# Local transformer: entry norm on the unshifted residual, the exact residual by GpSimd, fewer table loads, and a result normed and stored in two parts

### Which function is being tuned?

```python
def _layernorm(x): # over the last axis, 128 wide, eps 1e-5
...
for i in range(6):
    x = attn_layer(shift_tokens(x), Wqkv[i], q_scale[i], k_scale[i], Wo[i]) + x   # 16 heads of 64, windows of 32
    x = ffn_layer(shift_tokens(x), ln_g[i], ln_b[i], W1[i], b1[i], W2[i], b2[i]) + x
...
x = x + _layernorm(_L3_attn_ref(_layernorm(x), ...))
x = x + _layernorm(_L3_ffn_ref(_layernorm(x), ...))   # _L3_ffn_ref is the local transformer
```

### Which lines change?

VectorE picks the three tiles from the unshifted `x1` straight into `z` and norms them there (a constant of a row does not change its layer norm). GpSimd does the subtraction of the row constants and the pick into `xw`, in four and three operations, ahead of the work it has in the local transformer. ScalarE's loads of the logarithm and exponential table before turn 0 and in turns 0 to 2 are left out; the Gelu table is first loaded in turn 2. In the last turn VectorE takes the statistics of the result's first two tiles before it adds the last tile; these two are normed, added and stored apart from the third.

```diff
--- before.py
+++ after.py
@@ -254,16 +254,24 @@
         for i, pair in enumerate(HALVES):
             dve.wait_ge(sems.rstd_ready, t0 + i + 1)
             add_normed(core, dve, result.tile, pair)
-        for t in range(TILES):
-            dve.tensor_scalar(core.x[:, t], core.x1[:, t], core.shift[:, t:t + 1], None, ALU.subtract)
+        pick(dve, core.z[:], core.x1).then_inc(sems.picked, 1)
         dve.drain()
-        pick(dve, core.xw[:], core.x)
-        dve.drain()
-        row_statistics(core, dve, lambda t: core.xw[:, t], range(WORK), sems.var_ready)
+        row_statistics(core, dve, lambda t: core.z[:, t], range(WORK), sems.var_ready)
         dve.wait_ge(sems.rstd_ready, t0 + 3)
         for u in range(WORK):
-            last = dve.tensor_scalar(core.z[:, u], core.xw[:, u], core.mv[:, u, 0:1], core.rstd[:, u:u + 1], ALU.subtract, ALU.mult)
+            last = dve.tensor_scalar(core.z[:, u], core.z[:, u], core.mv[:, u, 0:1], core.rstd[:, u:u + 1], ALU.subtract, ALU.mult)
         last.then_inc(sems.zn_ready, 1)
+
+    @block.gpsimd
+    def _(pool):
+        pool.wait_ge(sems.picked, 1)
+        for t in range(TILES):
+            pool.tensor_scalar(core.x[:, t], core.x1[:, t], core.shift[:, t:t + 1], None, ALU.subtract)
+        pool.drain()
+        pool.tensor_tensor(core.xw[:], core.x[:, 0:WORK], core.t.pick[:, 0:1].unsqueeze(2).broadcast_to([P, WORK, D]), ALU.mult)
+        pool.tensor_tensor(core.y[:, 0:WORK], core.x[:, 1:1 + WORK], core.t.pick[:, 1:2].unsqueeze(2).broadcast_to([P, WORK, D]), ALU.mult)
+        pool.drain()
+        pool.tensor_tensor(core.xw[:], core.xw[:], core.y[:, 0:WORK], ALU.add).then_inc(sems.xw_ready, 1)
 
     @block.tensor
     def _(pe):
@@ -295,24 +303,28 @@
     @block.vector
     def _(dve):
         dve.drain()
-        row_statistics(core, dve, lambda t: core.z[:, t], range(WORK), sems.var_ready)
-        dve.wait_ge(sems.rstd_ready, t0 + 1)
-        for u in range(WORK):
-            dve.tensor_scalar(core.z[:, u], core.z[:, u], core.mv[:, u, 0:1], core.rstd[:, u:u + 1], ALU.subtract, ALU.mult)
-        dve.drain()
-        dve.tensor_tensor(core.z[:], core.z[:], core.xw[:], ALU.add).then_inc(sems.z_ready, 1)
+        dve.wait_ge(sems.xw_ready, 1)
+        row_statistics(core, dve, lambda t: core.z[:, t], (WORK - 1,), sems.var_ready)
+        for i, (a, b) in enumerate(((0, WORK - 1), (WORK - 1, WORK))):
+            dve.wait_ge(sems.rstd_ready, t0 + i + 1)
+            for u in range(a, b):
+                dve.tensor_scalar(core.z[:, u], core.z[:, u], core.mv[:, u, 0:1], core.rstd[:, u:u + 1], ALU.subtract, ALU.mult)
+            dve.drain()
+            dve.tensor_tensor(core.z[:, a:b], core.z[:, a:b], core.xw[:, a:b], ALU.add).then_inc(sems.z_ready, 1)
 
     @block.scalar
     def _(act):
         act.preload_act_table_set(LN_EXP)
-        act.wait_ge(sems.var_ready, t0 + 1)
-        inverse_deviation(core, act, range(WORK)).then_inc(sems.rstd_ready, 1)
+        for i, tiles in enumerate((range(WORK - 1), range(WORK - 1, WORK))):
+            act.wait_ge(sems.var_ready, t0 + i + 1)
+            inverse_deviation(core, act, tiles).then_inc(sems.rstd_ready, 1)
 
     @block.sync
     def _(sync):
-        sync.wait_ge(sems.z_ready, 1)
-        sync.dma_start(out, core.z[:].rearrange("p t d -> p (t d)")).then_inc(sems.stored, 16)
-        sync.wait_ge(sems.stored, 16)
+        for i, (a, b) in enumerate(((0, WORK - 1), (WORK - 1, WORK))):
+            sync.wait_ge(sems.z_ready, i + 1)
+            sync.dma_start(out[:, a * D:b * D], core.z[:, a:b].rearrange("p t d -> p (t d)")).then_inc(sems.stored, 16)
+        sync.wait_ge(sems.stored, 32)
 
 
 def inverse_sqrt(act, dst, src, logs, scale=1.0):
@@ -2041,12 +2053,12 @@
                 for c in range(CH):
                     act.activation(gl[:, c], ps[:, 7, c * P:(c + 1) * P], ACT.Gelu, bias=cols[:, 3 + c, l:l + 1]).then_inc(S.gelu_ready, 1)
 
-            act.preload_act_table_set(LN_EXP)
             act.wait_ge(w.loaded, 16)
             for n in range(STEPS + 2):
                 take_values(n - 1, 1)
-
-                act.preload_act_table_set(LN_EXP)
+                if exists(n - 3):
+
+                    act.preload_act_table_set(LN_EXP)
                 inverse_norms(n - 1, 1)
                 take_x(n)
                 squares(n, 0)
@@ -2182,6 +2194,9 @@
             dve.wait_ge(w.loaded, 16)
             for n in range(STEPS + 3):
                 sum_squares(n - 1, 1)
+                if n == STEPS + 2:
+                    dve.drain()
+                    row_statistics(core, dve, lambda t: z[:, t], range(WORK - 1), core.norm.var_ready)
                 add_ffn(n - 3)
                 invert_sums(n - 2)
                 take_outputs(n - 2)
@@ -2252,6 +2267,7 @@
         core.norm.var_ready, core.norm.rstd_ready, core.norm.xn_ready = sem("norm_var_ready"), sem("norm_rstd_ready"), sem("norm_xn_ready")
         core.norm.turned, core.norm.z_ready, core.norm.stored = sem("norm_turned"), sem("norm_z_ready"), sem("norm_stored")
         core.norm.x_ready, core.norm.xnT_ready, core.norm.zn_ready = sem("norm_x_ready"), sem("norm_xnT_ready"), sem("norm_zn_ready")
+        core.norm.picked, core.norm.xw_ready = sem("norm_picked"), sem("norm_xw_ready")
         core.constants_set = sem("constants_set")
         core.x_loaded = sem("x_loaded")
         core.tables_loaded = [sem(f"tables{n}_loaded") for n in range(2)]
```

### What did one profiled run look like?

One profiled execution on the slowest core, in us unless ns is written; L12 is line 12 of the kernel. 1 busy time (PEld: TensorE's weight loads), 2 busy tenths in 40 slices (PEclk: granted clock), 3 DMA queues, 4 the chain that ended last, 5 costly groups with the idle time before them and its releaser, 6 DMA issues.

```text
span 749.1 us, 19757 instructions; the slowest of 8 cores (740.2 to 749.1 us)
## 1 busy us (share of the span) xinstructions
PE 657.4 (88%) x8224; PEld 428.1 (57%) x8224; DVE 495.5 (66%) x1072; ACT 376.6 (50%) x714; POOL 211.2 (28%) x196
## 2 busy tenths in 40 slices
PE   6878787999889969888789989999999899999975
PEld 3344444788746634444236666676666666666663
DVE  4555454656554565645558878888888788888843
ACT  4654344444242223334345666666666566666643
POOL 3101111000010041000445445445445445544410
PEclk9999898999989986988989999999999999999999
DMA  3004242000030020000001212322322222311010
GB/s 80 2 2 154 94 170 103 2 1 2 1 126 1 1 88 1 1 1 1 1 22 31 62 52 59 90 73 72 91 72 72 60 75 62 90 41 33 24 32 11
DMA packets 12760, 36.59 MB, mean 49 GB/s; under 512 B 2432, under 2 KB 2944, under 8 KB 12288
## 3 DMA queue, kind: packets, MB, share of 16 engines
q1 hardware_dynamic: 12672, 35.34, 16.0%
HBM read 26.48 MB, written 0.20 MB: 36 GB/s over the span
## 4 chain that ended last, share of the span: by engine, by line
PE 49%; ACT 15%; DVE 14%; issue 14%; DVEq 5%; POOL 2%; POOLq 1%; ACTq 1%
PE ps L1747 7%; PE ps L1847 5%; PE ps L1115 4%; DVEq L2073 2%; PE ps L1757 2%; ACT L2049 2%; PE ps L1835 2%; DVE lt_ss L2074 2%; PE ps L1125 2%; PE ps L929 2%; PE ps L1372 2%; ACT lt_pr L2003 2%; PE ps L1770 1%; PE ps L884 1%; ACT L2037 1%
## 5 line engine op out<-in xcount | busy, mean ns | idle before, releaser
L1693 POOL TENSOR_TENSOR lt_qb<-lt_qa,lt_qb 128x1024 f32<-128x1024 f32 x36 | 85.1, 2365 | 144.2 <-DVE lt_qb L2092 144.2
L196 POOL TENSOR_SCALAR x<-x,shift 128x128 f32<-128x128 f32 x24 | 14.8, 632 | 230.6 <-DVE mv L127 230.6
L1747 PE MATMUL ps<-w_layer,lt_xT 128*128 128x512 f32 x144 | 75.4, 630 | 4.6 <-ACT lt_xT L1954 2.3
L1698 POOL TENSOR_TENSOR lt_rot<-lt_qb,lt_rr 128x1024 f32<-128x1024 f32 x36 | 68.4, 1901 | 38.2 <-ACT lt_rr L321 38.2
L2089 DVE TENSOR_TENSOR lt_qa<-ps,lt_rope 128x1024 f32<-128x1024 f32 x36 | 43.9, 1220 | 37.1 <-ACT lt_sq L1961 37.1
L1961 ACT ACTIVATE lt_sq<-ps 128x1024 f32<-128x1024 f32 x36 | 36.9, 1024 | 50.8 <-PE ps L1747 50.8
L118 PE MATMUL ps<-xnT,tables 128*128 128x512 f32 (+2 forms) x116 | 55.7, 601 | 6.2 <-DVE mv L127 6.2
L2092 DVE TENSOR_TENSOR lt_qb<-ps,lt_rope 128x512 f32<-128x512 f32 x72 | 46.0, 680 | 0.0
L2072 DVE TENSOR_REDUCE lt_ss<-lt_sq 128x16 f32<-128x1024 f32 x36 | 43.5, 1208 | 0.0
L1757 PEld LDWEIGHTS ps<-tables,lt_rot 128*128 128x128 f32 x288 | 33.0, 140 | 14.4 <-POOL lt_rot L1698 13.2
L1757 PE MATMUL ps<-tables,lt_rot 128*128 128x128 f32 x288 | 37.4, 273 | 3.8 <-POOL lt_rot L1698 3.8
(11 more groups left out here) (294 smaller groups left out, 1490.3 us busy)
## 6 DMA issues: line engine op xcount, KB each, us to landing
w_layer<-in_layers SPq DMA_DIRECT2D x18, 512.0 KB, 4.5
lt_vals<-lt_vals SPq DMA_DIRECT2D x36, 128.0 KB, 2.4
lt_vals<-lt_vals SPq DMA_DIRECT2D x60, 64.0 KB, 2.4
w_layer<-in_layers SPq DMA_DIRECT2D x6, 576.0 KB, 4.4
w_sublayer<-in_weights SPq DMA_DIRECT2D x1, 3076.0 KB, 12.7
w_sublayer<-in_weights SPq DMA_DIRECT2D x1, 2560.0 KB, 10.0
w_layer<-in_layers SPq DMA_DIRECT2D x6, 384.0 KB, 3.4
tables<-in_tables SPq DMA_DIRECT2D x1, 1777.5 KB, 7.8
```

Of the source, the lines that this page charges most:

```text
L1693: pool.tensor_tensor(qb[:, c], qa[:, c], qb[:, c], ALU.add)
L1698: pool.tensor_tensor(rot[:, c].rearrange(heads, c=HD), qb[:, c].rearrange(heads, c=HD), rr[:, c].unsqueeze(2).broadcast_to([P, HEADS, HD]) ...
L1747: last = pe.matmul(ps[:, a, :], turned_input(n), weights(n).qkv[:, a * BANK:(a + 1) * BANK], start=True, stop=True)
```

### What were the times without the change?

| what | us |
|---|---|
| median of 3 runs | 750.01 |
| the profiled execution | 750.65 |
| its span, slowest core (core 1); all cores | 749.1; 740.2 to 749.1 |
| TensorE busy in the span | 657.4 (88%) |
| row constants (`shift`) there; `z` normed | 352.19; 356.97 |
| pick of 3 tiles by VectorE, two operations | 0.42 and 0.62 |
| first table load after the norm (L2044); next (L2049) | 356.10 to 357.38; 357.38 to 358.66 |
| first rotary tables there (POOL) | 360.42 |
| squares of the first queries, ScalarE | 361.30 to 362.32 |
| key sums of step 0 end on VectorE; ScalarE takes them | 376.58; 377.31 |
| key sums of step 1 end on VectorE; ScalarE takes them | 397.11; 398.11 |
| last gate products on VectorE (L2166) end; last tile of `z` there | 742.57; 743.88 |
| last table load (L307) ends | 743.41 |
| ScalarE's root for the result's three tiles (L134, L136) | 745.08 to 745.64 |
| result's norm (L301); adding `xw` (L303) | 745.68 to 746.54; 746.61 to 747.17 |
| store issued | 747.19 |

### Faster or slower?

About level: a run takes 0.45% less time than it did.

The changed kernel took 749.01 us, the median of 20 runs; the kernel before took 752.6 us in the 20 runs that count beside it (750.01 in the first three of them). The ratio is 0.9955, with a 95% interval of 0.9936 to 0.9974: of 750 us, 3.4 us less (2.0 to 4.8). The ratio and its interval leave disturbed executions out, and the two medians do not (without them they are about 748.1 and 750.9).

What follows compares the result with a forecast made beforehand. The prediction took the change to act at the two ends of the last sublayer, where TensorE waits for a serial chain. Its terms, 0.5 + 0.7 + 1.0 + 1.0 = 3.2 us saved, gave 746.8 us, range 744.6 to 748.9.

Steps and rivals of the forecast that it cites:

- The entry: Start of the last sublayer: first products start at 362.0 instead of 362.52, held by GpSimd's tables; 0.5 us kept of 2.2.
- The load of turn 1: Turn 1: without the 1.28 us load ScalarE waits only for VectorE's key sums, 376.62 for 377.31; 0.7 us earlier.
- The load of turn 2: Turn 2: without the 1.28 us load ScalarE waits only for VectorE's key sums, 397.13 for 398.11; 1.0 us earlier.
- The end: End of the last sublayer: two of three statistics fit before the last tile, store earlier and a third as large; 1.0 us.
- The sum: Whole kernel: entry 0.5, turn 1 0.7, turn 2 1.0 and end 1.0 make 3.2 us.
- The way to the other side: Entry and turn 1: GpSimd some 3 us longer, TensorE's clock falls earlier in the longer wait; near 752 us; slower: 0.05.
- The range: Whole kernel's time: 744.6 to 748.9 us around the predicted 746.8.

### Why the prediction got the mechanism of the ends right, and the time and one of its steps wrong

The main cause: of the change's parts, the table loads and the end carry the gain, and TensorE's clock in turn 1 takes part of it back. With the loads left out alone, the last tile of `z` came 3.1 us sooner (388.12 for 391.21, median of eight cores, from the last row constants) and the kernel took 0.996 of the time before. With the loads kept and the rest of the change made, it came 0.5 us sooner (by the mean of the cores, not at all). The end in two parts, from the start of the last tile's sum, took 1.37 us less in every kernel that had it (4.17 for 5.54). By the medians those three add up to 4.9 us; the whole change gave 2.1 by the medians and 2.7 by the means of one execution, and 3.4 us (2.0 to 4.8) by the timed ratio.

Where the rest went, by the medians up to the second step's query products: leaving out the loads alone brought them 2.7 us forward, the rest of the change alone 0.4, both together none (30.98 us after the row constants for 30.81). Of the 3.3 us lost, 1.2 are lost at the first step's products. GpSimd's exact residual stands ahead of the first rotary tables, so the products start at 9.93 us with or without the loads, while in the kernel before, where no residual delays the tables, leaving out the loads brought 1.2 us there. The other 2.1 are lost between the first and the second step's products, which lie 21.05 us apart, and 18.99 with the loads alone left out, and there the cause is TensorE's clock: its work ahead of the rotated queries was early by 2 us, the queries by 0.4 only, and in the 4.30 us between (2.69 before) the granted clock went from 1.00 to 0.50. With four more pairs of filler products on TensorE in that wait (products that only keep it busy), and nothing else changed, the transposes behind the wait took 1.09 us instead of 1.97, the stretch 18.80 us, and the end came 3.2 us sooner (391.5 for 394.7; 2.5 by the mean). With the residual moved to turn 18 instead, the first products started at 8.17 us and the end came at 391.4. These are events of one execution of each kernel; the timed ratios, 0.9955 for the change, 0.9941 with more filler and 0.9951 with the residual late, overlap in their intervals and do not rank the three.

Step by step, by the means of the eight cores where the cores differ:

- The entry, put at 0.5 us because GpSimd's residual would hold the rotary tables back: 0.4 measured (first query products at 9.93 for 10.33). The forecast of what would end the wait was right: the products were released by GpSimd's tables, which ended 9.85 us after the row constants, 9.8 by the forecast's sum. The seven operations took from 352.71 to 358.16, 5.45 us, against 5.2 summed up.
- The load of turn 1, put at 0.7 us because ScalarE would take the key sums that much sooner and the next projections follow: this is the step that failed. It held the key sums and TensorE's pace fixed, and took the shift of ScalarE's wait for a shift of TensorE's start. ScalarE did take the key sums 0.04 us after they ended, but with the transposes ahead of them slower they ended at 24.84 us after the row constants for 24.38, so ScalarE took them only 0.24 us sooner, the entry's 0.4 included (24.88 for 25.12). From the first to the second step's query products it took 21.1 us on five cores and 19.0 on three, for 20.46 before: 0.2 us sooner in the mean. The transposes took 1.97 us on all cores, for 1.09 on seven of eight before, and on five of them the next projection stayed at 1.2 GHz as well (3.4 us; 1.98 on the other three).
- The load of turn 2, put at 1.0 us in the same way: 0.96 measured (18.18 us from the second to the third step's products for 19.14).
- The end, put at 1.0 us for norming and storing two tiles ahead of the third: right in kind, too small. From the start of the last sum of `z` to the end of the result's last sum it took 2.54 us for 3.58; from there to the span's end 1.63 for 1.96. It put 0.1 us on the smaller last store, which gave 0.33, and 0.9 on the rest, which gave 1.04; together 1.4.
- The sum: the four measured terms make 2.9 us, and 0.2 went again between the third step's query products and the last tile (341.37 us for 341.15 in the mean), which leaves the 2.7 of the means. That the forecast 3.2 us lies so near the timed 3.4 is in part luck: turn 1 gave 0.5 us less than put down, the end 0.4 more.
- The way to the other side: it feared GpSimd 3 us longer and a clock that falls earlier. The first did not come; VectorE's norm beside GpSimd's work took 1.01 us for 0.86. The second did, after a wait only 1.6 us longer, and it had no term in the sum. Nor was the clock of the kernel before at half all the way from 372 to 381, as it said: in three windows of 3 us from 371.19 on it was granted 0.57, 0.86 and 0.71.
- The range, 744.6 to 748.9, missed 749.01 by 0.1 us though the forecast change, 3.2 us, is close to the measured 3.4: it took the time before as fixed at 750.01, the median of three runs, and the same kernel had a median of 752.6 in all 20. A sum of a few us on a kernel whose executions differ by several needs that spread in its range.

The eight transposes of 128 columns in fp32 took 1.97 us at a granted clock of 0.50 and 1.09 at 1.00; most of them start 0.213 us apart in the one case and 0.109 in the other, a factor of 1.95. The Trainium skill, TensorE: Matmul & The Clock Gate, section "Wait — 56ns, not 53.3ns?", gives back-to-back products of 128 columns every 106.7 ns on the cold array and every 55.6 on the warm one, a factor of 1.9. The trace agrees with the factor; the times here are twice the page's.

After the change, VectorE's operation on the 16 key sums of the first step (375.02, 1.25 us) ended 0.02 us after GpSimd's sum of 1024 columns (373.90 and 2.35 us). It is no single case: of the 36 operations of this kind on the slowest core, 16 started when GpSimd's sum had ended and took 0.17 to 0.18 us; the other 20 started during it, took 0.69 to 1.27 and ended 0.02 to 0.04 us behind it. The Trainium skill, SBUF — State Buffer, section "SBUF: two separate sides", says of the port pair that VectorE shares with GpSimd in a 2-port mode or with two SBUF inputs that whoever starts first has it for the whole instruction, and the other waits. These times agree, though no row names the mode; the norm beside the residual lost only 0.15 us.

What stays open: why three cores got the full clock back before the next projection and five did not, with the first key products at equal times within 0.03 us, and how often it is three. In the clock's records the three are the cores where it fell last, 16.07 to 16.17 us after the row constants for 15.79 to 16.01 on the five, and it was back at 22.9 to 23.0 there and at 29.4 to 29.7 on the five; no run shows that the one causes the other. One execution was looked at for each kernel.

### What carries over to other kernels?

Work that is moved to an idle engine goes behind what that engine still owes the critical path: an exact residual needed only at the end may wait for a late gap, not stand ahead of the first tables. When a start is pulled forward, look at every consumer of the same moment, and at how long TensorE then waits with its filler spent; filler sized for the old wait of 2.69 us was too short for the new one of 4.30. A forecast of a few us needs a term for the clock at each such wait, and the spread of the executions in its range.

### What did the runs show that was not expected?

- The length of the wait alone does not settle the clock: after the same 2.69 us the eight transposes took 1.09 us on seven cores before the change (1.53 on one), 1.97 on six with the loads left out alone, and 1.43 to 1.87 with the residual late. After 3.2 us, with the loads kept, they took 1.09 on seven.
- A clock that falls early is not always the dearer: with the loads left out alone it fell before the transposes, was back by the next projection (1.98 us for 3.6), and the second step's query products started 2.7 us sooner, where 1.2 (measured at the first products) and 0.7 (the forecast for turn 1) make 1.9.
- A load of a table that is already in place takes its full 1.28 us: the two loads of the same set that stood back to back at the entry before the change took 1.28 us each.
- One more stop of TensorE, late in the sublayer, can cost nearly as much as the change gained: on one core of the kernel with four more pairs of filler it stood still for 1.55 us within a series of small products, waiting for nothing that the profile shows, then it was granted 0.53 of its clock in the 3.6 us from 589.4 on, and the projection behind took 3.28 us for 1.98 on another core. Together that is 2.9 us, which the next query products were late.
